# A transformer chain on one core: a pipelined first stage, its input's low part moved to VectorE

### Which function is being tuned?

```python
def layer0(x):                       # adapter: one of 16 experts for each batch
    hidden = gelu(x @ down_W.T + down_b)
    hidden = hidden @ expert_W[domain_id].T + expert_b[domain_id] + domain_emb[domain_id]
    return layernorm(hidden @ up_W.T + up_b + x) * ln_gamma + ln_beta
def layer1(x):                       # rotates features 4i..4i+1 by theta, 4i+2..4i+3 by phi
    return stack([x0*ct + x1*st, -x0*st + x1*ct, x2*cp + x3*sp, -x2*sp + x3*cp])
def layer2(x):
    scale, shift = split(silu(sin_emb(timestep)) @ W_ada + b_ada)
    x = layernorm(x) * (1 + scale) + shift
    q, k, v = x @ Wq + bq, x @ Wk + bk, x @ Wv + bv
    x = x + softmax(mask(q @ k.T / sqrt(32) + bias)) @ v @ Wo + bo      # 16 heads
    return x + gelu2((layernorm(x) * g2 + beta2) @ W1 + b1) @ W2 + b2
def layer3(x): ...                   # causal attention and feed-forward, then x + gate * (out - x)
```

### Which lines change?

`constants` is gone: its work stands in `front`, ahead of the blocks, where the four chosen experts are fetched by index in place of sums over all sixteen, and the rotation tables and scale and shift are made on four partitions, written to memory and read back to all 128. In the loop the transposition of block n moves into block n + 1 (`y` has two slots), behind the first two up products; the hidden, expert and mixed parts stand one block ahead, the input's split two blocks ahead. The low part of the transposed input, `x_tl`, is made by VectorE behind the second reciprocal instead of by GpSimd. `projection`, which `project` uses too, has three PSUM banks instead of two and four slots of `out_h` and `out_l` instead of two; `front` has one slot of `xt` instead of two. The core of the diff:

```diff
--- before.py
+++ after.py
...
-                self.constants(memory)
                 self.front(memory)
...
+        xt = [(sb(f"xt_h_{i}_", [P, DC, TB], F32R), sb(f"xt_l_{i}_", [P, DC, TB], F32R)) for i in range(xt_slots)]
+        xt = [xt[i % xt_slots] for i in range(2)]
+        OUTS = 4
...
-        BANKS = (6, 7)
+        BANKS = (5, 6, 7)
...
-            if 2 <= i < 10:
-                pe.wait_ge(taken, 8 * n + i - 1)
+            if 3 <= i < 11:
+                pe.wait_ge(taken, 8 * n + i - 2)
             else:
-                need(pe, values_out, 4 * n + (i - 9 if i >= 10 else i - 1))
-            out = psum[:, BANKS[i % 2], :]
+                need(pe, values_out, 4 * n + (i - 10 if i >= 11 else i - 2))
+            out = psum[:, BANKS[i % 3], :]
...
-        y = sb("y", [P, TT, D])
+        y = sb("y", [P, 2, TT, D])
...
+                def iteration(pe, n, b, half, project):
+                    up_product(n, 0)
+                    up_product(n, 1)
+                    if project:
+                        turn(n - 1, 1 - half)
+                    up_product(n, 2)
+                    up_product(n, 3)
+                    if not project:
+                        ada_product()
+                    if follows(n, 1):
+                        down_product(n + 1)
+                    if project:
+                        project(0)
+                    if follows(n, 1):
+                        expert_product(n + 1, b if half + 1 < BPS else b + 1)
+                    if project:
+                        for k in range(1, 12):
+                            project(k)
+
...
+                    take_turned(n - 1)
+                    if follows(n, 1):
+                        take_hidden(n + 1)
+                    deviation_of(n, 0)
+                    project(0)
+                    if follows(n, 1):
+                        take_mixed(n + 1, b_next)
+                    for k in range(1, 5):
                         project(k)
-                    deviation_of(n, 0)
-                    project(3)
-                    if not last:
-                        split_input(act, n + 1)
-                    for k in range(4, 8):
+                    if follows(n, 2):
+                        split_input(n + 2)
+                    for k in range(5, 9):
                         project(k)
-                    if not last:
-                        take_hidden(n + 1)
-                    project(8)
-                    if not last:
-                        take_mixed(*after(n, b, half))
                     deviation_of(n, 1)
                     for k in range(9, 12):
                         project(k)
-                    for c in range(DC):
-                        act.wait_ge(turned, n * DC + c + 1)
-                        if c == 0:
-                            need(act, proj.projected, 12 * (n - 1))
-                        act.activation(proj.xt[half][0][:, c, :], psum[:, 4 + c % 2, :], ACT.Copy).then_inc(xt_high, 1)
-
-                act.wait_ge(biases_in, biases_all)
+
+                def final(act, project):
+                    take_turned(NB - 1)
+                    for k in range(12):
+                        project(k)
...
-                def split_input(pool, n):
-                    pool.wait_ge(x_high, n + 1)
-                    need(pool, down_done, n)
-                    pool.tensor_tensor(x_tl[:, :, :], x_t[:, :, :], x_th[:, :, :].bitcast(F32), ALU.subtract
-                                       ).then_inc(x_low, 1)
...
+                def split_input(n):
+                    dve.wait_ge(x_high, n + 1)
+                    need(dve, down_done, n)
+                    dve.tensor_tensor(x_tl[:, :, :], x_t[:, :, :], x_th[:, :, :].bitcast(F32), ALU.subtract
+                                      ).then_inc(x_low, 1)
...
+                    need(dve, turned, (n - 1) * DC)
+                    need(dve, rows_stored, DMA * TT * (n - 1))
+                    take(0)
+                    take(1)
+                    if project:
+                        split_turned(n - 1)
+                    take(2)
+                    take(3)
+                    variance(0)
+                    if project and follows(n, 1):
                         split_hidden(n + 1)
+                    low(0)
+                    inverse_deviation(0)
+                    if isinstance(n, int) and n < 2:
+                        dve.wait_ge(rotation_in[n], DMA)
+                    rotate(0, 1)
+                    if first:
+                        weights.low_parts(dve, 2)
+                        take_ada()
+                    elif follows(n, 1):
+                        split_mixed(n + 1, b_next)
+                    rotate(1, 2)
+                    low(3)
+                    if first:
+                        split_hidden(n + 1)
+                    rotate(2, 4)
+                    low(5)
+                    rotate(3, 6)
+                    if first:
+                        split_mixed(n + 1, b_next)
                     variance(1)
-                    if not last:
-                        split_mixed(*after(n, b, half))
-                    project(8)
+                    low(7)
                     inverse_deviation(1)
+                    if follows(n, 2):
+                        split_input(n + 2)
+                    if isinstance(n, int) and n < 2:
+                        dve.wait_ge(ada_tables_in[n], DMA)
                     for t in range(TT):
-
-                        shifted = scratch[:, t % 2, :]
-                        if t == 0 and isinstance(n, int) and n == 0:
-                            dve.wait_ge(self.ada_moved, 3 * DMA)
-                        link(dve.scalar_tensor_tensor(out=shifted, in0=y[:, t, :], scalar=moments[:, 1, t, 0:1],
-                                                      in1=self.scale1[:, b, :], op0=ALU.subtract, op1=ALU.mult))
-                        dve.scalar_tensor_tensor(out=y[:, t, :], in0=shifted, scalar=rstd[:, 1, t:t + 1],
-                                                 in1=self.shift[:, b, :], op0=ALU.mult, op1=ALU.add
-                                                 ).then_inc(rows_ready, 1)
-                    for c in range(DC):
-                        dve.wait_ge(xt_high, n * DC + c + 1)
-                        dve.tensor_tensor(proj.xt[half][1][:, c, :], psum[:, 4 + c % 2, :],
-                                          proj.xt[half][0][:, c, :].bitcast(F32), ALU.subtract).then_inc(xt_low, 1)
-                    project(9)
-                    project(10)
+                        apply(t)
+                    if first:
+                        weights.low_parts(dve, 3)
...
+                dve.wait_ge(experts_in, (3 + B) * DMA)
+                dve.wait_ge(ident_steps, 4)
+                choose(0)
+                split_hidden(0)
+                for b in range(1, B):
+                    choose(b)
+                dve.tensor_tensor(expert_bias[:, :], bsum[:, 0:B], bsum[:, B:2 * B], ALU.add).then_inc(expert_biased, 1)
+                dve.wait_ge(expert_biased, 1)
+                split_mixed(0, 0)
...
+                for b in range(B):
+                    chosen_row = sp.value_load(index[0:1, b:b + 1], min_val=0, max_val=E - 1)
+                    sp.dma_start(expert_raw[:, b, :], ins["L0_expert_W"][bass.ds(chosen_row, 1), :, :]
+                                 .rearrange("e a o -> a (e o)")).then_inc(experts_in, DMA)
...
+                sp.wait_ge(rotation_made, 8)
+                sp.wait_ge(beta_made, 4)
+                sp.dma_start(table_rows[:, 0:3 * D], rows[0:B, 0:3, :].rearrange("b k d -> b (k d)")
+                             ).then_inc(rotation_out, DMA)
+                sp.wait_ge(rotation_out, DMA)
+                for i, batches in enumerate((slice(0, 1), slice(1, B))):
+                    sp.dma_start(tables[:, batches, 0:3, :].rearrange("p b k d -> p b (k d)"),
+                                 table_rows[batches, 0:3 * D].partition_broadcast(P)).then_inc(rotation_in[i], DMA)
...
-                        act.activation(affine[:, c % 2, :], psum[:, 4 + c % 2, :], ACT.Identity, bias=beta[:, c:c + 1],
+                        act.activation(affine[:, c % 2, :], psum[:, 3 + c % 2, :], ACT.Identity, bias=beta[:, c:c + 1],
```

More of the change, by code:

```diff
@@ new lines, in front @@
+        proj = self.projection(memory, 0, 1, {"w_ada": [P, DC, 2 * D], "b_ada": [P, 2 * D], "gamma": [P, D],
+                                              "beta": [P, D], "table_rows": [P, 5, D]})
+        w_ada, b_ada, gamma, beta, rows = (proj.early[name] for name in ("w_ada", "b_ada", "gamma", "beta", "table_rows"))
+        table_rows = nc.dram_tensor("table_rows_out", [B, 5 * D], F32, kind="Internal").ap()
+        weights = proj.weights = Weights(self, [
+            [(ins["L0_down_WT"].rearrange("(c p) a -> p c a", p=P), *(part[:, :, :] for part in down), 1.0),
+             (ins["L0_up_WT"], *(part[:, :] for part in up), 1.0)]] + proj.weight_groups("L2_"))
```

(172 more changed lines are left out.)

532 lines of the change are left out of this document (217 added, 315 removed).

### What did one profiled run look like?

How to read it: one execution, slowest core, us unless ns; L and a number is a source line. 1 busy time by engine, 2 the same in 40 slices (tenths; PEclk the granted TensorE clock), 3 DMA queues, 4 the chain that set the end, 5 groups by cost and what they waited for, 6 DMA issues and landing times. The chain is left out here.

```text
span 4488.1 us, 79949 instructions
## 1 busy us (share of the span) xinstructions
PE 4038.0 (90%) x25192; PEld 3023.6 (67%) x25192; DVE 2638.9 (59%) x5402; ACT 2086.5 (46%) x3807; POOL 1726.7 (38%) x1570
## 2 busy tenths in 40 slices
PE   2677889999999997999999798788988969999999
PEld 1565656666666665888888676665555548888887
DVE  6776658888888884333333233287887854333332
ACT  2222258888788883111111122288887842111111
POOL 3122158888888882222222100055555521111111
PEclk6888989999999998999999899899999989999999
DMA  3456599999899983000010177633232330010000
GB/s 129 162 197 212 208 343 340 328 343 332 316 338 329 329 276 130 29 29 29 29 41 26 58 265 263 243 110 120 103 133 95 141 134 31 29 31 29 29 29 19
DMA packets 388257, 713.33 MB, mean 159 GB/s; under 512 B 32292, under 2 KB 184356, under 8 KB 387752
## 3 DMA queue, kind: packets, MB, share of 16 engines
q1 hardware_dynamic: 387880, 708.80, 44.7%
HBM read 515.73 MB, written 192.95 MB: 158 GB/s over the span
## 5 line engine op out<-in xcount | busy, mean ns | idle before, releaser
L772 POOL TENSOR_TENSOR bias<-bias,mask 128x1024 f32<-128x1024 f32 x384 | 813.2, 2153 | 6.9 <-DMA bias<-bias 4.7
L2175 DVE TENSOR_TENSOR ff_act_l<-ff_act_full,ff_act_h 128x512 fp32r<-128x512 f32 x256 | 220.0, 859 | 993.6 <-POOL ff_act_h L2143 993.6
L2110 ACT ACTIVATE ff_act_full<-psum,ff_b 128x512 f32<-128x512 f32 x256 | 176.6, 690 | 1244.2 <-PE psum L92 1244.2
L665 DVE CUSTOM_DVE_ANT_0 shifted<-psum,bias 128x1024 f32<-128x1024 f32 x512 | 620.6, 1212 | 58.8 <-PE psum L597 48.4
L2143 POOL TENSOR_SCALAR ff_act_h<-ff_act_full 128x512 fp32r<-128x512 f32 x256 | 162.8, 636 | 1239.4 <-ACT ff_act_full L2110 1239.3
L719 ACT ACTIVATE weights<-shifted,least 128x1024 f32<-128x1024 f32 x512 | 589.9, 1152 | 90.3 <-DVE least L665 81.7
L607 PE MATMUL psum<-ident,weights 128*128 128x128 f32 x4096 | 557.7, 279 | 8.1 <-issue 4.7
L607 PEld LDWEIGHTS psum<-ident,weights 128*128 128x128 f32 x4096 | 445.6, 141 | 162.5 <-issue 137.1
L1236 POOL TENSOR_SCALAR normal<-weights,inverse 128x896 f32<-128x896 f32 (+7 forms) x512 | 381.9, 749 | 341.1 <-DVE inverse L1157 246.6
L1182 ACT ACTIVATE weights<-shifted,least 128x896 f32<-128x896 f32 (+7 forms) x512 | 397.0, 776 | 96.7 <-DVE least L1138 83.5
L1138 DVE CUSTOM_DVE_ANT_0 shifted<-psum,ahead 128x896 f32<-128x896 f32 (+7 forms) x512 | 381.5, 746 | 72.0 <-PE psum L1057 42.9
(11 more groups left out here) (215 smaller groups left out, 7218.5 us busy)
## 6 DMA issues: line engine op xcount, KB each, us to landing
bias<-bias SPq DMA_DIRECT2D x512, 512.0 KB, 5.8
k_stack<-k_stack_rows SPq DMA_DIRECT2D x128, 512.0 KB, 7.1
q_stack_rows<-out_h SPq DMA_DIRECT2D x128, 256.0 KB, 2.5
q_stack_rows<-out_l SPq DMA_DIRECT2D x128, 256.0 KB, 2.6
k_stack_rows<-out_h SPq DMA_DIRECT2D x128, 256.0 KB, 2.5
k_stack_rows<-out_l SPq DMA_DIRECT2D x128, 256.0 KB, 2.6
q_pair<-q_stack_rows SPq DMA_DIRECT2D x64, 512.0 KB, 6.4
q_stack<-q_stack_rows SPq DMA_DIRECT2D x64, 512.0 KB, 6.9
```

Of the source, the lines that this page charges most:

```text
L665: dve.tensor_tensor_reduce(out=shifted[:, u % 2, :], in0=psum[:, bank:bank + 2, :].rearrange("p b n -> p (b n)"), in1=bias[:, u % RING, :] ...
L772: pool.tensor_tensor(bias[:, u % RING, :], bias[:, u % RING, :], mask[:, tile, :], ALU.add).then_inc(summed, 1)
```

### How fast was the old version?

| | us |
|---|---|
| median of 3 runs | 4490.02 (4486.6 to 4490.04) |
| profiled execution: its own time / its span | 4489.92 / 4488.1 |
| busy in the span: TensorE, VectorE, ScalarE, GpSimd | 4038.0 (90%), 2638.9 (59%), 2086.5 (46%), 1726.7 (38%) |
| 64 sums over the experts, VectorE, from 21.11 | 22.83 |
| first rows of the first block taken from PSUM | 90.1 |
| first transposition of rows | 133.9 |
| last values copied out of the first stage | 590.0 |
| fourth stage, 2640 to 2680: TensorE busy | 34.92 of 40 |

### Did it help?

The edit saved 3.6% of the run time.

The changed kernel takes 4326.57 us (4323.72 to 4330.47) against 4488.31 us, a ratio of 0.9644 (95% interval 0.9627 to 0.966). Its profiled execution has a span of 4323.4 us against 4488.1, 164.7 us less. Marks in the two traces say where they went: the first weight load of block 0's projections, the ends of the last value copies (`out_v`) of the first and of the fourth stage, the first load of the fourth stage's rows, and the last issue of a store of `attended`.

The account below looks back on a forecast made before the run. One order of work, VectorE's late rows, then transposition, split and projections, was taken to bind the first stage, with no engine full. Terms 84 + 50 + 10 = 144, so 4490 - 145 = 4345 us, between 4308 and 4400.

Parts of the forecast that it names:

- an earlier start: Prologue: first rows about 50 us earlier, as 22.8 us of expert sums and most of the weight wait go.
- 10 from the fourth stage: Last project stage: its projections share the third bank and the slots, giving perhaps 10 us.
- The loop's term: First stage's blocks: period falls from 61 to 49 us, seven blocks give 7 x 12 = 84 us.
- TensorE's work: First stage, per block: with fewer idle gaps and a better clock it should need about 43 us.
- 40 of work and 8 to 10 of waits: First stage's period: 40 us of work plus 8 to 10 us of links and waits for the turn, 49 us.
- The feared period of 68 us: First stage: VectorE's single ordered stream waits in turn with TensorE, period 68 us, ending near 4500 us; chance of slower 0.04.
- the mechanism named for the loop: First stage: VectorE finishes rows late, then transposition, split and projections follow in one order; 61 us a block.
- TensorE's waits for the split of the hidden part: First stage before the change: TensorE waits 45.5 us over six blocks for the hidden split.
- Moving the low part: First stage: VectorE gains 2.3 us but escapes GpSimd's 4.5 us one, beside which its rotation steps stretch.

Follow-up runs that it names:

- both orders: Changed kernel with transposition back at its own block's end and next block's down, expert, hidden, mixed parts behind projections 7 and 8: 4339.55 us, 0.9669.
- 53 fills: Kernel before with 53 tiny VectorE writes that nothing reads, ahead of the causal attention: 4474.99 against 4491.92 us, 0.9965.
- 75 fills: Changed kernel with 75 tiny VectorE writes that nothing reads, ahead of the causal attention: 4324.75 us, 0.963.

### Why was the prediction right, and where its reasons were not?

The main cause of the 162 us is the first stage, 121.8 us shorter in the trace: its first projection starts at 103.8 instead of 140.1 us, and from there it takes 365.0 instead of 450.5, because a block takes 49.5 instead of 61.1 us. VectorE's busy time hardly shrank (213.2 and 210.2 us in five blocks); its idle time did, from 92.2 to 37.5 us, and TensorE's from 70.0 to 24.0. Another 21 us come from the fourth stage and 20 from the causal attention.

- The forecast was 4345 us, between 4308 and 4400, as 84 us from seven blocks of 49 instead of 61 us, 50 from an earlier start and 10 from the fourth stage (144 in sum, of which it made 145). Measured: 85.5, 36.3 and 21.3, and 20.4 us in the causal attention that no term held. The loop's term came out; the errors of the others, -14, +11 and +20, make up nearly all of the 18 us by which the kernel beat the forecast. Inside the loop's term, TensorE's work was put at 43 us a block, with fewer gaps and a better clock: it measured 44.8 (47.1 before), at a mean granted clock of 0.95 in place of 0.89. The 49 us were 40 of work and 8 to 10 of waits; VectorE was busy 42.0 and idle 7.5 us a block. The feared period of 68 us, VectorE waiting in turn with TensorE, did not come.
- The step that failed is the mechanism named for the loop: that the transposition, waiting for VectorE's last rows of its own block, binds the order. Five steady blocks of the kernel before (179.31 to 484.77 us) show no wait of TensorE for these rows: VectorE had finished them when TensorE ended its projections, and inside the transposition TensorE waited 5.1 us for VectorE in all five. One of them, first VectorE's last row, then TensorE's last projection and its transposition, which starts without idle time:

```profile
256.16 0.75 DVE L1716 SCALAR_TENSOR_TENSOR y<-front_scratch,front_rstd,ada_shift 128x512 f32<-128x512 f32 x1
...
258.23 0.39 PE L92 MATMUL psum<-wv_h,xt_l 128*128 128x512 f32 x1
258.46 1.03 PE L1535 MATMUL psum<-ident,y 128*128 128x128 f32 x8
```

  With the transposition put back into its own block the changed kernel took 4322.2 us, no longer than with it carried over. So that the loop's term came out at the right size is in part luck: the part of the change named as its cause brought nothing by itself.
- TensorE's waits for the split of the hidden part (45.5 us over six blocks) were read as a cost of their own too; with the hidden and mixed parts put back to their old place the kernel took 4330.0 us and that wait stayed at 1.6 us in five blocks. In the kernel before it was where a TensorE ahead of a late VectorE came to stand. VectorE in turn waited 42.0 us in five blocks for ScalarE's `out_h`. The stores out of the two slots do not explain that by themselves: with two banks and two slots put back ScalarE waited longer for stores than in the kernel before (83.7 against 54.6 us), but VectorE only 17.2 us for `out_h`.
- No single part carries the loop's gain of 11.5 us a block. Undone in groups, both orders give back 2.6, the third bank and the slots together 2.6, VectorE's low part 2.1 us. That is 7.3; the other 4.3 us a block have no measured cause. They may lie in the parts' covering for each other, or in what no run undid (the input's split two blocks ahead, the up products no longer between projections). The trace of the kernel before points to the input's split: once a block, amid the projections, ScalarE stood 3.3 to 4.0 us for the load of the next block's input, 18.8 us over five blocks, and a wait of VectorE for `out_h` of 3.3 to 4.8 us came right behind, 19.9 of its 42.0 us. One block:

```profile
282.94 1.91 ACT L1546 ACTIVATE x_th<-x_t 128x2048 fp32r<-128x2048 f32 x1 [4.01 <-DMA x_t<-x_T]
...
286.16 0.75 DVE L1347 SCALAR_TENSOR_TENSOR out_l<-psum,qk_bias,out_h 128x512 f32<-128x512 f32 x1 [3.96 <-ACT out_h L1340]
```

  The changed kernel splits the input a block earlier and has no such wait. No run put that split back, and all parts undone at once were not tried, so this stays open.
- Moving the low part was forecast at 2.3 us more on VectorE against the stretch of its rotation steps beside GpSimd. Both are there: it takes 2.29 us, and back on GpSimd it stretched a 0.74 us step to 4.28 us, made a block 2.1 us longer and the whole 15 us (4341.5 us). The Trainium skill, "SBUF — State Buffer", section "Who interferes with whom", says that a VectorE instruction with two SBUF inputs and a GpSimd instruction that reads SBUF exclude each other for a whole instruction; the trace agrees.
- The start gained 36 us, not 50. The first rows came 44.8 us earlier (90.1 to 45.3) and the first transposition 43.8 us (133.9 to 90.1), but the first projection came 13.7 us behind it instead of 6.2: amid the transposition TensorE waited 4.3 us for VectorE's split instead of 0.6, and two up products and a down product now stand in front of the projection where one up product stood. No run put the old start back; this is read from the two traces. TensorE's timeline in the changed kernel:

```profile
78.07 0.79 PE L90 MATMUL psum<-up_h,mixed_h 128*128 128x512 f32 x1 [9.82 <-DVE mixed_l L1562]
90.14 1.97 PE L1379 MATMUL psum<-ident,y 128*128 128x128 f32 x8 [9.14 <-DVE y L1623]
96.42 1.97 PE L1379 MATMUL psum<-ident,y 128*128 128x128 f32 x8 [4.31 <-DVE xt_l L1569]
```

- The fourth stage gained twice what was forecast: ScalarE's waits for the stores, 114 us there, were gone with four slots. With two slots that stage took 359.6 us again (335.4 with four); with two banks and four slots it stayed at 334.8.
- The causal attention's gain has nothing to do with its work or the projections. The kernel before with nothing but 53 fills put ahead of that stage on VectorE made it 713.4 instead of 734.1 us, the whole 0.9965 of the time (0.9953 to 0.9976). At each of five returns of its loop VectorE waited 4.2 to 4.6 us for instructions, with the fills or in the changed kernel 2.1 to 2.4. With the fills these waits are 11.2 us shorter in sum. Nearly all the rest is TensorE's busy time in the stage, 637.5 us in place of 647.2: behind four of the five returns its granted clock no longer fell.

### What carries over to other kernels?

When two engines wait for each other, a long wait in the trace names where an engine came to stand, not what made it late: account for the other engine's work and idle time, and follow its waits, before a piece of the order is called the cause. Give results enough out slots that no engine waits for a store; in a stage that is otherwise full, two more slots gave 24 us of 360. A large change moves the code behind it too: compare the untouched stages, and do not credit the change with what they gain.

### What did the runs show of the hardware that was not expected?

The place of a loop in an engine's program costs time. The DMA view of the kernel before, from 3089.7 to 3094.5 us, shows four instruction packets while VectorE waits at the loop's return:

```profile
q14 instruction: 4, 0.03, 2.3%
```

and in the changed kernel, from 2941.4 to 2943.8 us, two:

```profile
q14 instruction: 2, 0.02, 2.7%
```

So a return waits for one pair of about 16 KB (2.1 us) or, in the kernel before, for two pairs one after the other (4.5 us). The Trainium skill, "Runtime: NRT & Kernel Launch", section "Instruction fetch mechanics", says that instructions come in blocks of 16 KiB and that a taken branch out of the two blocks held stalls for a fetch; the size of a pair agrees. That the place can cost a second fetch is shown by the 53 fills: with them the same return of the kernel before has two packets and a wait of 2.13 us. Which places do is open: 75 fills, which gave the loop of the changed kernel the instruction count of the kernel before, did not bring the longer wait.

The longer wait also costs TensorE its clock. At each of the five returns of the kernel before TensorE waited 3.7 to 4.1 us, and over the 4 us behind each its granted clock was 0.50 to 0.65, mostly or wholly the lower of its two levels (1.2 of 2.4 GHz). With the 53 fills TensorE waited 8.2 us at all five in place of 19.4, and the clock behind them was 1.00 four times and 0.75 once. A window of 4 us behind the second return of the kernel before, and one behind the first return of the same kernel with the fills (length; busy us and instructions of TensorE's matmuls, its weight loads, VectorE, ScalarE and GpSimd; granted clock, DMA share, GB/s):

```profile
3188.20:3192.20 4.00, 3.85 (x19) 2.59 (x19) 2.77 (x11) 2.47 (x6) 1.50 (x2) 0.50 0.01 2
...
3095.00:3099.00 4.00, 3.67 (x38) 2.14 (x38) 3.94 (x13) 3.64 (x10) 1.87 (x3) 1.00 0.01 4
```

In 4 us TensorE made 19 matmuls at the lower level and 38 at the higher.
